# Two mixture-of-experts layers around sparse attention: the first layer's weighting, summing, shared expert and top-4 search rearranged

## Chip, cores and metric

One NeuronCore of one Trainium2 chip runs the whole network as one program. The metric is device time in microseconds; the time before is 1613.37 us, the median of 3 runs (1611.94 to 1616.93).

## The reference, cut to what matters

Four layers follow each other on x of 4 x 1024 tokens by 256 channels, all in float32. Each is `x = layernorm(x + layer(x))`: a state-space mixer, a first mixture of experts (16 experts, 4 per token, plus one shared expert), an attention with a count mask, and a second mixture of experts (16 experts, 2 per token). The part that the change touches is the first mixture:

```python
scores = sigmoid(xt @ gate_w.T)                 # 4096 tokens x 16 experts
_, idx = top_k(scores + gate_b, 4)
w = take_along_axis(scores, idx)                # weights of the four chosen experts
w = w / sum(w) * 2.5
y = sum over chosen e of w_e * ((silu(g) * u) @ w2_e.T),  [g, u] = split(xt @ w13_e.T)
y = y + (silu(g) * u) @ w2_s.T,                 [g, u] = split(xt @ w13_s.T)   # shared expert
```

Each of g and u has 128 channels. Its result goes through the layernorm into the query, key and value projections of the attention, and query and key are rotated (rotary embedding).

## The kernel before, in words

The network is a chain of stages, each a block of five engine programs with a barrier between blocks. Those that matter here:

- **Set-up block** (`network`, L2249 to L2260). SyncE loads the logits, waits for them, then issues the load of x (4 MB) and of the 16 experts' weights w13 (4 MB) and w2 (2 MB), the last two with a rearrangement that cuts them into pieces of 1 KB. The block ends when SyncE has issued the last.
- **dispatch** (L834; `d_` names, called here with K=4). ScalarE takes the sigmoid. VectorE then finds the top 4 of 16 for 32 x 128 tokens in four rounds of whole-array operations of 128 x 512 elements (maximum, compare, break ties, maximum, compare, mask out), works out the four weights per token (slot_w), counts tokens per expert with TensorE's help (pW, pN), gives every expert whole tiles of 128 slots (at most 144 tiles), and works out the expert of each tile (tile_exp) and the slot of each token (slot_of). Then the list is turned round, from slot to token: per tile of tokens VectorE builds two one-hot arrays (oh_lo, oh_hi), ScalarE scales one by the token number (oh_hw), and TensorE multiplies them (pI). The result is slot_tok.
- **experts0** (L694; `e_` names): 144 tiles in a software pipeline of depth 3. POOL copies four columns of slot_tok (L724, once in four tiles) and gathers 128 rows of x1_d for each tile by an indirect DMA (L727) into one of eight buffers xg. TensorE in step s transposes tile s (L755), multiplies tile s-1 by its expert's w13 (L766), transposes the product of tile s-2 (L773), and multiplies tile s-3 by w2 (L780). VectorE copies the transpose (L819) and multiplies silu(g) by u (L825); ScalarE does the silu (L796), the copy of the transpose (L801) and the copy of the result out of PSUM (L806); SyncE stores it in y_d (L735). The expert of a tile is read from tile_exp into registers. Before each four gathers POOL waits on xT_full, TensorE's count of transposed tiles: gathers of tiles s to s+3 overwrite the buffers of tiles s-8 to s-5, and so wait for the transposes of s-5.
- **combine** (L1033; `c_` names), called with first=True: for each of 32 tiles of tokens POOL gathers the four expert rows from y_d into separate buffers (L1101). TensorE, ScalarE and VectorE compute the shared expert of the tile (c_xc, c_pC, c_pH, c_hh, c_pHT, c_pY), VectorE adds it to x (L1193) and adds the four gathered rows, each times its slot_w (L1199), takes mean and variance (L1213, L1217), and normalises (L1143). Then come the transposes (L1290), the projections pQ of query and key (L1299) and pV (L1303), the bias additions on VectorE (L1173, L1176), and the rotary embedding: cosine product on VectorE (L1158), the two sine products on POOL (L1118, L1119), and difference and sum on VectorE (L1164, L1165). 

Order is set by semaphores and by the order of the instructions on each engine; there is no planner.

Of the kernel before, what the change touches and what calls it, by code (L numbers as in the profile page):

```python
# [7 lines left out]
ALU = mybir.AluOpType  # L8
# [7 lines left out]
P = 128  # L16
# [43 lines left out]
def hold(eng, T):  # L60


    eng.sem_inc(T["held"], 1)  # L63
# [377 lines left out]
def mixer_out(nc, T, ctx, sem, x_res, x1, ident, zs, zsil, yz, yn, yrep, w_out, ln_g, ln_b, res, xo, xoT,  # L441
# [18 lines left out]
    with ExitStack() as pctx, nc.Block() as block:  # L460
# [163 lines left out]
        def _(sp):  # L624
# [3 lines left out]
            def body(s, h, q, on):  # L628
                if on(0):
                    sp.wait_ge(xo_done, (s + 3) * GT)  # L630
                    sp.dma_start(T["x1_d"].rearrange("(t p) d -> p t d", p=P)[:, bass.ds(s * GT, GT), :],
                                 xo[:, q * GT:(q + 1) * GT, :]).then_inc(x1_stored[q], 16)
# [61 lines left out]
def experts0(nc, T, n, pre):  # L694
    with ExitStack() as ctx:
# [6 lines left out]
        xg = [sb(f"xg{i}", [P, D]) for i in range(8)]  # L702
# [11 lines left out]
        with ExitStack() as pctx, nc.Block() as block:  # L714
# [17 lines left out]
            def _(sp):  # L732
                def body(s, h, q, on):
                    sp.wait_ge(y_done, s + 3)
# [6 lines left out]
            def _(pe):  # L741
# [7 lines left out]
                def body(s, h, q, on):  # L749
# [24 lines left out]
                    if on(3):  # L774
# [3 lines left out]
                        pe.wait_ge(y_done, t + 1)  # L778
# [5 lines left out]
            def _(act):  # L784
                act.sem_inc(sg_done, 2)
                act.sem_inc(ht_done, 2)
                act.sem_inc(y_done, 2)
                for i in range(2):
                    act.sem_inc(y_stored[i], 16)

                def body(s, h, q, on):
                    if on(1):
# [9 lines left out]
                    if on(3):  # L802
                        t, r = s - 3, (q - 3) % 2
                        act.wait_ge(y_full, t + 3)
                        act.wait_ge(y_stored[r], (h * 2 + (q - 3) // 2 + 1) * 16)
                        act.activation(yo[r][:, :], pY[r][:, 0:D], ACT.Identity).then_inc(y_done, 1)  # L806
                steps(act, n, 3, 4, body)
# [23 lines left out]


# [197 lines left out]


# [1130 lines left out]
def shape_tables():  # L2162

    p, t = np.arange(P), np.arange(NT)
    c32 = np.zeros((P, 224), np.float32)
# [3 lines left out]
    c32[:, 192:224] = BL * p[:, None] + t[None, :] - MID_ID  # L2169
    c16 = np.zeros((P, 4 * SLOTS0 + 2 * P), np.float16)  # L2170
# [6 lines left out]
def network(nc, W):  # L2177

    with ExitStack() as ctx:
# [6 lines left out]
        def dram(name, shape):  # L2186
# [6 lines left out]
        c32 = sb("c32_sb", [P, 224])  # L2193
# [6 lines left out]
            "x1_d": dram("x1_d", [N, D]), "x2_d": dram("x2_d", [N, D]), "x3_d": dram("x3_d", [N, D]),  # L2200
# [11 lines left out]
            "c32": {"rev": c32[:, 0:16], "thr": c32[:, 16:48], "iota": c32[:, 48:192]},  # L2212
# [36 lines left out]
        with nc.Block() as block:  # L2249
# [5 lines left out]
            def _(sp):  # L2255
                sp.dma_start(T["logits"][:, :, :], T["logits_d"].rearrange("(p i) e -> p i e", i=BL)).then_inc(T["logits_in"], 16)
                sp.wait_ge(T["logits_in"], 16)
                sp.dma_start(x[:, :, :], T["x1_d"].rearrange("(p i) d -> p i d", i=BL)).then_inc(T["x1_in"], 16)
# [83 lines left out]
```

## Time and profile before

| What | us |
|---|---|
| Median of 3 runs | 1613.37 |
| Lowest, highest | 1611.94, 1616.93 |
| Span of the profiled execution | 1614.7 |
| PE busy in the span | 999.7 (62%) |
| DVE busy | 998.7 (62%) |
| POOL busy | 705.1 (44%) |
| ACT busy | 515.9 (32%) |

PE is TensorE's matmuls, PEld its weight loads, DVE VectorE, ACT ScalarE, POOL GpSimd, SPq the queue of SyncE. The profiled execution is given by its span alone; the span is 0.08% above the median of the runs, so the two are used as one. No engine is busy throughout: the stages have different limits, and the profile has to be read stage by stage. The rows of a busy matmul include a pipelined end, so the distance between starts is the better measure.

### The profile page before, as it was taken

Reading aid. Unit: us, or ns where it says so; the run is one execution under the profiler, and the core shown is the slowest. Engines: PE = TensorE matmul, PEld = TensorE weight load, DVE = VectorE, ACT = ScalarE, POOL = GpSimd, SP = SyncE. Lnnn points to the kernel's source line nnn. Section 1 sums busy time; section 2 is a strip of 40 time slices with the busy share of each in tenths; the row PEclk is TensorE's granted clock in tenths of the full one; section 3 lists DMA queues with packets and bytes.
Section 4 is the critical chain, followed back from the end, with each engine's and each line's share of the span. In section 5 each row is a group of like instructions: output and inputs, shape, how many; then the busy total and the mean of one; then the engine's idle time right before and its main releaser. Section 6 shows DMA issues by size and latency. Waiting matters only on the chain. (4 is left out here: it accounts for less than half of the span.)

```text
span 1614.7 us, 25482 instructions
## 1 busy us (share of the span) xinstructions
PE 999.7 (62%) x4407; PEld 688.7 (43%) x4408; DVE 998.7 (62%) x2576; ACT 515.9 (32%) x1353; POOL 705.1 (44%) x876
## 2 busy tenths in 40 slices
PE   6989848930599999976767670000195279999200
PEld 2434327930377777743444430000164157777100
DVE  4334426718834444436767689999776857777465
ACT  3655446400544444432111100000064234444100
POOL 0000011100065555537777756709353066665575
PEclk9999968955599999978888895555598589999655
DMA  5000030153045555563232213040056023333244
GB/s 172 1 0 0 0 102 31 56 195 102 3 144 151 149 152 153 141 229 108 83 87 83 75 37 62 0 119 0 16 176 235 0 89 104 105 105 96 82 130 123
DMA packets 115623, 149.13 MB, mean 92 GB/s; under 512 B 29449, under 2 KB 98921, under 8 KB 114678
## 3 DMA queue, kind: packets, MB, share of 16 engines
q1 hardware_dynamic: 95606, 94.07, 18.0%
q0 software_dynamic: 19968, 54.55, 12.6%
q8 instruction: 13, 0.21, 0.1%
q14 instruction: 36, 0.29, 0.1%
HBM read 101.04 MB, written 47.53 MB: 92 GB/s over the span
## 5 line engine op out<-in xcount | busy, mean ns | idle before, releaser
L727 POOL DMA_INDIRECT e_xg<-x_d,e_ix x144 | 137.3, 954 | 64.2 <-issue 34.1
L766 PE MATMUL e_pH<-R,e_xT 128*128 x576 | 151.8, 386 | 6.5 <-issue 6.4
L1101 POOL DMA_INDIRECT R<-y_d,c_ix x128 | 131.2, 1025 | 54.7 <-issue 31.9
L1894 PE MATMUL ao_pT<-ident_sb,ao_oc 128*128 128x128 f32 x64 | 13.7, 301 | 198.7 <-DMA ao_bias<-in_bo 198.7
L825 DVE TENSOR_TENSOR e_hh<-e_sg,e_pH 128x128 f32<-128x128 f32 x144 | 41.5, 288 | 120.7 <-ACT e_sg L796 120.7
L766 PEld LDWEIGHTS e_pH<-R,e_xT 128*128 128x128 f32 x576 | 99.1, 192 | 18.6 <-issue 10.8
L415 POOL TENSOR_TENSOR mx_y_rs<-mx_y_var,half 128x32 f32<-128x32 f32 x1 | 5.4, 5432 | 231.1 <-DVE mx_y_var L406 231.1
L2114 ACT ACTIVATE e_hT<-e_pHT,be,g 128x128 f32<-128x128 f32 x160 | 64.5, 453 | 94.5 <-PE e_pHT L2079 94.5
L1894 PEld LDWEIGHTS ao_pT<-ident_sb,ao_oc 128*128 128x128 f32 x64 | 8.5, 170 | 199.6 <-DMA ao_bias<-in_bo 199.1
L2026 POOL DMA_INDIRECT e_xg<-x_d,e_ix x80 | 80.9, 1011 | 28.4 <-POOL e_ix L2023 16.5
L2070 PE MATMUL e_pH<-R,e_xT 128*128 x320 | 85.2, 390 | 6.4 <-ACT e_xT L2103 5.7
L780 PE MATMUL e_pY<-R,e_hT 128*128 x288 | 87.7, 387 | 0.2
L2087 PE MATMUL e_pY<-R,e_hT 128*128 x320 | 85.4, 389 | 0.7 <-ACT e_hT L2114 0.5
L819 DVE COPY e_xT<-e_pX 128x256 f32<-128x256 f32 x144 | 61.2, 425 | 36.4 <-PE e_pX L755 36.4
L1299 PE MATMUL c_pQ<-w_qkv,R 128*128 128x512 f32 x128 | 75.9, 725 | 1.0 <-DVE R L1173 0.8
L237 PE MATMUL mx_pA<-x,mx_w_in 128*128 x128 | 62.5, 641 | 17.9 <-DMA x<-in_xT 8.9
L1101 POOL DMA_INDIRECT c_yg<-y_d,c_ix x64 | 63.2, 987 | 23.3 <-issue 16.3
L796 ACT ACTIVATE e_sg<-e_pH 128x128 f32<-128x128 f32 x144 | 39.9, 277 | 103.9 <-PE e_pH L766 103.9
L724 POOL COPY e_ix<-slot_tok 128x4 int32 x36 | 6.7, 185 | 149.6 <-PEq L742 113.4
L2032 POOL TENSOR_TENSOR e_rs<-e_var,half 128x1 f32<-128x1 f32 x80 | 51.0, 638 | 44.4 <-DVE e_var L2140 43.8
L806 ACT ACTIVATE e_yo<-e_pY 128x256 f32<-128x256 f32 x144 | 55.2, 383 | 36.0 <-PE e_pY L780 20.3
L1011 PE MATMUL d_pI<-d_oh_hw,d_oh_lo 128*128 128x144 f16 (+1 forms) x192 | 31.9, 290 | 55.5 <-DVE d_oh_lo L990 30.1
(279 smaller groups left out, 2786.8 us busy)
## 6 DMA issues: line engine op xcount, KB each, us to landing
y_d<-e_yo SPq DMA_DIRECT2D x224, 128.0 KB, 1.7
R<-in_W SPq DMA_DIRECT2D x32, 256.0 KB, 2.6
x<-in_xT SPq DMA_DIRECT2D x4, 1024.0 KB, 7.3
x<-in_x SPq DMA_DIRECT2D x1, 4096.0 KB, 14.0
x_d<-mx_work SPq DMA_DIRECT2D x8, 512.0 KB, 3.0
x<-x_d SPq DMA_DIRECT2D x1, 4096.0 KB, 12.7
R<-in_w13T SPq DMA_DIRECT2D x1, 4096.0 KB, 24.3
R<-in_rope SPq DMA_DIRECT2D x4, 1024.0 KB
```

The lines of the kernel that those rows point to most:

```text
L237: mm = pe.matmul(ring[n % 2][:, :], w_in[:, k, m * P:(m + 1) * P], xin[:, k, bass.ds(b * L + g * 512, 512)], start=k == 0, stop=k == KD - 1)
L727: pool.indirect_dma_start(xg[q][:, :], None, T["x1_d"], bass.IndirectOffsetOnAxis(ap=ix[q // 4][:, q % 4:q % 4 + 1], axis=0)).then_inc(x_i ...
L766: mm = pe.matmul(pH[r][:, 0:D], xT[r][:, k, :], w, start=k == 0, stop=k == KD - 1)
L780: pe.matmul(pY[r][:, 0:D], hT[r][:, :], w, start=True, stop=True).then_inc(y_full, 1)
L806: act.activation(yo[r][:, :], pY[r][:, 0:D], ACT.Identity).then_inc(y_done, 1)
L819: dve.tensor_copy(xT[r][:, :, :].rearrange("p k n -> p (k n)"), pX[r][:, 0:D]).then_inc(xT_done, 1)
L1101: pool.indirect_dma_start(yg[q % 4][:, k, :], None, T["y_d"], bass.IndirectOffsetOnAxis(ap=ix[q // 4][:, q % 4, k:k + 1], axis=0)).then_in ...
L1299: mm = pe.matmul(pQ[r][:, :], lhs[r][:, k, :], w[:, k, 0:2 * D], start=k == 0, stop=k == KD - 1)
L2026: pool.indirect_dma_start(xg[q][:, :], None, T["x3_d"], bass.IndirectOffsetOnAxis(ap=ix[q // 4][:, q % 4:q % 4 + 1], axis=0)).then_inc(x_i ...
L2070: mm = pe.matmul(pH[r][:, 0:D], xT[r][:, k, :], row(w1[:, :, k, :], e), start=k == 0, stop=k == KD - 1)
L2087: mm = pe.matmul(pY[r][:, 0:D], hT[r][:, k, :], row(w2[:, :, k, :], e), start=k == 0, stop=k == KD - 1)
L2114: ins = act.activation(hT[r][:, k, :], pHT[r][:, k * P:(k + 1) * P], ACT.Gelu, scale=g1[:, k, bass.ds(e, 1)], bias=be1[:, k, bass.ds(e, 1)])
```

## The change

- **Weights.** dispatch0, a new function, takes the place of dispatch for the first mixture. It computes a dense array comb (128 x 32 x 16) of weights instead of slot_w and stores it in 16 more columns of x1_d, whose rows become 272 elements long. experts0 gathers rows of 272 into xg, and the copy out of PSUM (L806) multiplies by the tile's column of comb, `xg[:, 256 + e]`; ScalarE reads the expert numbers into registers for it.
- **One more wait.** Since xg is now read at the end of a tile's pipeline, POOL waits before each four gathers also for y_done of tile s-5.
- **Sums.** combine0 takes the place of combine: each gather adds its rows to x in the DMA, four per tile, each waiting for the one before of the same tile. The biases go in by a matmul of one row; all rotary products are VectorE's.
- **Shared expert.** It is computed in dispatch0 in 8 groups of 512 tokens, in 10 steps, `shared(0)` to `shared(9)`, five before the one-hot phase and five between chunks of 6 tiles of it.
- **Top 4.** 32 max and 32 match_replace instructions (128 x 20 elements each), and later 32 max for the slots, replace the rounds.
- **Loads.** w13 and w2 are laid out by the host as each partition needs them and are issued inside dispatch0.

```diff
@@ experts0: POOL, SyncE, TensorE, ScalarE @@
-        xg = [sb(f"xg{i}", [P, D]) for i in range(8)]
+        xg = [sb(f"xg{i}", [P, D + E_]) for i in range(8)]
                     if q % 4 == 0:
                         pool.wait_ge(xT_full, s + 4)
+                        pool.wait_ge(y_done, s + 4)
-                    sp.wait_ge(y_done, s + 3)
+                    sp.wait_ge(y_done, s + 9)
-                        pe.wait_ge(y_done, t + 1)
+                        pe.wait_ge(y_done, t + 7)
-                act.sem_inc(y_done, 2)
+                act.sem_inc(y_done, 8)
-                        act.activation(yo[r][:, :], pY[r][:, 0:D], ACT.Identity).then_inc(y_done, 1)
-                steps(act, n, 3, 4, body)
+                        e = experts.of(q, 3)
+                        hold(act, T)
+                        act.activation(yo[r][:, :], pY[r][:, 0:D], ACT.Identity,
+                                       scale=xg[(q - 3) % 8][:, bass.ds(D + e, 1)]).then_inc(y_done, 1)
+                steps(act, n, 3, 8, body)
@@ dispatch0, new @@
+                for t in range(NT):
+                    own.mark(dve.max(top8[:, t, :], work[:, t, :]))
+                own.settle()
+                own.step(dve.memset(top8[:, :, K:8], FAR_BELOW))
+                for t in range(NT):
+                    own.mark(dve.match_replace(left[:, t, :], top8[:, t, :], work[:, t, :], -1e30))
+                own.settle()
+                dve.tensor_tensor(mask[:, :, :], left[:, :, 0:E_], work[:, :, 0:E_], ALU.not_equal).then_inc(mask_done, 1)
...
+                dve.tensor_tensor(comb[:, :, :], sel[:, :, :], bcE(wsum[:, :]), ALU.mult).then_inc(comb_done, 1)
+                add_shared(0)
+                dve.wait_ge(counted, 1)
...
+                def shared(i):
+                    if i < QG:
+                        for half in range(2):
+                            if i + half > 0:
+                                pe.wait_ge(xT_done, 2 * i + half)
+                            for t in range(2):
+                                for k in range(KD):
+                                    mm = pe.transpose(pT[:, (t * KD + k) * P:(t * KD + k + 1) * P],
+                                                      x[:, GT * i + 2 * half + t, k * P:(k + 1) * P], ident[:, :])
+                            mm.then_inc(xT_full, 1)
+                    if 1 <= i <= QG:
+                        g = i - 1
...
+                        for m, acc in enumerate((pG, pU)):
+                            for k in range(KD):
+                                mm = pe.matmul(acc[:, :], T["w13s"][:, k, m * IN0:(m + 1) * IN0],
+                                               xT[g % 2][:, k, :, :].rearrange("p t n -> p (t n)"), start=k == 0, stop=k == KD - 1)
+                        mm.then_inc(h_full, 1)
+                    if i >= 2:
+                        g = i - 2
+                        pe.wait_ge(hT_done, g + 1)
+                        for half in range(2):
...
+                            for t in range(2):
+                                mm = pe.matmul(pY[half][:, t * D:(t + 1) * D],
+                                               hT[g % 2][:, (2 * half + t) * P:(2 * half + t + 1) * P], T["w2s"][:, :],
+                                               start=True, stop=True)
+                            mm.then_inc(y_full, 1)
...
+                for c, tiles in enumerate(chunks):
+                    for t in tiles:
+                        invert(t)
+                    if EARLY + c < QG + 2:
+                        shared(EARLY + c)
@@ combine0, new @@
+                for s in range(NT + 5):
+                    if s % 4 == 0 and s >= 8:
+                        g = s // 4 - 2
+                        pool.wait_ge(var_done, g + 1)
+                        pool.tensor_tensor(rs[g % 2][:, :], var[g % 2][:, :], T["half"][:, 0:4], ALU.pow).then_inc(rs_done, 1)
+                    for k in range(K):
+                        t = s - k
...
+                        if k > 0:
+                            pool.wait_ge(y_in[t % RING], 16 * (K * (t // RING) + k))
+                        pool.indirect_dma_start(x[:, t, :], None, T["y_d"],
+                                                bass.IndirectOffsetOnAxis(ap=T["slot_of"][:, t, k:k + 1], axis=0),
+                                                compute_op=ALU.add).then_inc(y_in[t % RING], 16)
...
+                for s in range(NT + LAG + 2):
+                    if s < NT:
+                        moments(s)
+                    if s == LAG + 2:
+                        dve.wait_ge(T["rope_in"], T["rope_n"])
+                    if s >= LAG + 2:
+                        rotate(s - LAG - 2)
+                    if 0 <= s - LAG < NT:
+                        normalise(s - LAG)
...
+                for t in range(NT + 1):
+                    if t < NT:
+                        pe.wait_ge(xo_done, t + 1)
...
+                            mm = pe.transpose(pX[t % 2][:, k * P:(k + 1) * P], xo[t % 4][:, k * P:(k + 1) * P], ident[:, :])
+                        mm.then_inc(xo_turned, 1)
+                    if t > 0:
+                        u = t - 1
...
+                            pe.matmul(pQ[u % 2][:, :], lhs[u % 2][:, k, :], w[:, k, 0:2 * D], start=k == 0, stop=False)
+                        pe.matmul(pQ[u % 2][:, :], one_row[:, :], bias[:, 0:2 * D], start=False, stop=True).then_inc(qk_full, 1)
@@ network @@
-                sp.dma_start(T["w13"], W["w13T"].rearrange("e (k p) n -> p e k n", p=P)).then_inc(T["w0_in"], 16)
-                sp.dma_start(T["w2"], W["w2T"].rearrange("e p n -> p e n")).then_inc(T["w0_in"], 16)
-        dispatch(nc, T, 4, SLOTS0, True, c32[:, 192:224], "d0_")
+        dispatch0(nc, T, W, c32[:, 192:224], "d0_")
```

In combine0 LAG is 6; `rotate(t)` is a product with the cosines (128 x 512, out of PSUM), two products with the sines (128 x 256, out of PSUM) and an addition (128 x 512).

## Rows read from the trace of the kernel before

**Rows 1.** Windows by stage: us, busy of PE, PEld, DVE, ACT, POOL, granted clock, DMA share, GB/s
```profile
415.00:440.50 25.50, 22.06 (x128) 12.37 (x128) 22.79 (x65) 22.60 (x32) 0.00 (x0) 0.50 0.00 0
440.50:704.30 263.80, 246.26 (x1296) 200.31 (x1296) 102.33 (x288) 120.99 (x433) 144.00 (x180) 0.98 0.50 143
704.30:974.00 269.70, 182.96 (x608) 111.06 (x608) 185.58 (x456) 49.76 (x160) 191.24 (x208) 0.85 0.32 98
```

**Rows 2.** Groups by line in combine: busy, mean ns of one, idle before
```profile
L1101 POOL DMA_INDIRECT R<-y_d,c_ix x128 | 131.2, 1025 | 54.7 <-issue 31.9 <-POOL R L1119 14.2 <-POOL c_ix L1096 7.1
...
L1199 DVE SCALAR_TENSOR_TENSOR c_sm<-R,slot_w,c_sm 128x256 f32<-128x256 f32 x128 | 63.0, 492 | 2.9 <-DMA R<-y_d,c_ix 1.9
...
L1173 DVE TENSOR_TENSOR R<-c_pQ,w_qkv 128x512 f32<-128x512 f32 x32 | 22.1, 690 | 45.6 <-POOL R L1119 44.2 <-DVE R L1158 1.4
...
L1108 POOL TENSOR_TENSOR c_rs<-c_var,half 128x4 f32<-128x4 f32 x8 | 8.4, 1051 | 10.2 <-DVE c_var L1220 10.1
```

**Rows 3.** Timeline of the set-up block and of dispatch: start, us, engine, line
```profile
346.40 17.63 SPq L2260 DMA_DIRECT2D R<-in_w2T  x1
...
364.51 1.28 ACT L887 ACT_TABLE_LOAD   x1 [23.78 <-PEq L2249]
...
385.30 0.69 DVE L931 TENSOR_TENSOR d_mask<-d_cand,d_oh 128x512 f16<-128x512 f32 x1
...
392.54 0.18 DVE L944 TENSOR_SCALAR d_wsum<-d_wsum 128x32 f32<-128x32 f32 x1
...
415.89 22.60 ACT L896 ACTIVATE d_oh_hw<-d_oh_hi,c_sb 128x576 f16<-128x576 f16 x32 [49.45 <-DVE d_oh_hi L993]
...
439.34 0.31 DVE L997 TENSOR_SCALAR slot_tok<-d_pI 128x144 int32<-128x144 f32 x1 [1.86 <-PE d_pI L1011]
```

**Rows 4.** DMA issues: the load of x, KB and median us from issue to landing
```profile
x<-x_d SPq DMA_DIRECT2D x1, 4096.0 KB, 12.7
```

**Rows 5.** Timeline of TensorE late in combine
```profile
941.26 0.44 PE L1290 MATMUL c_pX<-ident_sb,c_xo 128*128 128x128 f32 x2 [1.65 <-DVE c_xo L1143]
...
941.53 1.88 PE L1299 MATMUL c_pQ<-w_qkv,R 128*128 128x512 f32 x4
...
943.25 1.03 PE L1303 MATMUL c_pV<-w_qkv,R 128*128 128x256 f32 x4
```

**Rows 6.** ScalarE copies of 512 elements out of PSUM: ns min/median/max
```profile
L542 ACT ACTIVATE mx_dtl<-mx_pX x16: 592/597/613, 271.5 to 336.2; 128x512 f32<-128x512 f32 x16
```

**Rows 7.** Timeline of experts0 in steady state: eight tiles, and one POOL release
```profile
502.04 0.38 PE L755 MATMUL e_pX<-ident_sb,e_xg 128*128 128x128 f32 x2
...
505.50 0.38 PE L755 MATMUL e_pX<-ident_sb,e_xg 128*128 128x128 f32 x2
...
507.13 0.97 POOL L727 DMA_INDIRECT e_xg<-x_d,e_ix  x1 [0.81 <-POOL e_ix L724]
...
508.32 0.60 PE L780 MATMUL e_pY<-R,e_hT 128*128 x2
...
509.05 0.38 ACT L806 ACTIVATE e_yo<-e_pY 128x256 f32<-128x256 f32 x1 [0.17 <-PE e_pY L780]
...
509.95 0.60 PE L780 MATMUL e_pY<-R,e_hT 128*128 x2
...
515.91 0.27 PE L755 MATMUL e_pX<-ident_sb,e_xg 128*128 128x128 f32 x1
```

**Rows 8.** The gathers of experts0 (L727): us from issue to landing
```profile
DMA to landing us min/median/max: 2.7/3.0/5.9
```

**Rows 9.** Timeline of TensorE in combine after two idle gaps of 3 us
```profile
775.08 0.43 PE L1290 MATMUL c_pX<-ident_sb,c_xo 128*128 128x128 f32 x2 [2.94 <-DVE c_xo L1143]
...
775.35 1.88 PE L1299 MATMUL c_pQ<-w_qkv,R 128*128 128x512 f32 x4
...
845.80 0.69 PE L1290 MATMUL c_pX<-ident_sb,c_xo 128*128 128x128 f32 x2 [3.00 <-DVE c_xo L1143]
...
846.27 3.23 PE L1299 MATMUL c_pQ<-w_qkv,R 128*128 128x512 f32 x4
```

More of the change, by code:

```diff
@@ L630, in body @@
                     sp.wait_ge(xo_done, (s + 3) * GT)
-                    sp.dma_start(T["x1_d"].rearrange("(t p) d -> p t d", p=P)[:, bass.ds(s * GT, GT), :],
+                    sp.dma_start(T["x1_d"].rearrange("(t p) d -> p t d", p=P)[:, bass.ds(s * GT, GT), 0:D],
                                  xo[:, q * GT:(q + 1) * GT, :]).then_inc(x1_stored[q], 16)
@@ L786, in _ @@
                 act.sem_inc(ht_done, 2)
-                act.sem_inc(y_done, 2)
+                act.sem_inc(y_done, 8)
                 for i in range(2):
                     act.sem_inc(y_stored[i], 16)
+                experts = Experts(act, T, n)
                 def body(s, h, q, on):
+                    experts.before(h, q)
+                    experts.after(h, q)
                     if on(1):
@@ L2164, in shape_tables @@
     p, t = np.arange(P), np.arange(NT)
-    c32 = np.zeros((P, 224), np.float32)
+    c32 = np.zeros((P, 226), np.float32)
     c32[:, 0:E_] = E_ - np.arange(E_)
@@ L2169, in shape_tables @@
     c32[:, 192:224] = BL * p[:, None] + t[None, :] - MID_ID
+    c32[:, 224], c32[:, 225] = p, p + P
     c16 = np.zeros((P, 4 * SLOTS0 + 2 * P), np.float16)
@@ L2192, in network @@
         half = sb("half", [P, NT])
-        c32 = sb("c32_sb", [P, 224])
+        c32 = sb("c32_sb", [P, 226])
         c16 = sb("c16_sb", [P, 4 * SLOTS0 + 2 * P], F16)
@@ L2199, in network @@
             "mixed": dram("mixed", [2, N]), "states": dram("states", [N]),
-            "x1_d": dram("x1_d", [N, D]), "x2_d": dram("x2_d", [N, D]), "x3_d": dram("x3_d", [N, D]),
+            "x1_d": dram("x1_d", [N, D + E_]), "x2_d": dram("x2_d", [N, D]), "x3_d": dram("x3_d", [N, D]),
             "y_d": dram("y_d", [SLOTS0 * P, D]),
@@ L2211, in network @@
             "slot_of": sb("slot_of", [P, NT, 4], I32), "slot_w": sb("slot_w", [P, NT, 4]),
-            "c32": {"rev": c32[:, 0:16], "thr": c32[:, 16:48], "iota": c32[:, 48:192]},
+            "c32": {"rev": c32[:, 0:16], "thr": c32[:, 16:48], "iota": c32[:, 48:192], "tile_no": c32[:, 224:226]},
             "c16": {"iota": c16[:, 0:4 * SLOTS0].rearrange("p (n k) -> p n k", k=4),
@@ L2281, in network @@
             x2_rows = T["x2_d"].rearrange("(p i) d -> p i d", i=BL)
-            combine(nc, T, 4, x, lambda s: x2_rows[:, bass.ds(s, 1), :].rearrange("p i d -> p (i d)"), True, "c0_")
+            combine0(nc, T, lambda s: x2_rows[:, s, :], "c0_")
             attend(nc, T, W)
@@ L2320, in layouts @@
         "ln_g": m("ln_g").reshape(CI, P).T, "ln_b": m("ln_b").reshape(CI, P).T, "ident": np.eye(P, dtype=np.float32),
-        "gateT": f("gate_w").T, "gate_b": f("gate_b"), "w13T": f("w13").transpose(0, 2, 1),
-        "w2T": f("w2").transpose(0, 2, 1), "w13s": f("w13_s").T, "w2s": f("w2_s").T,
+        "gateT": f("gate_w").T, "gate_b": f("gate_b"), "w13T": f("w13").transpose(2, 0, 1).reshape(KD, P, E_, 2 * IN0).transpose(1, 2, 0, 3).reshape(P, -1),
+        "w2T": f("w2").transpose(2, 0, 1).reshape(P, -1), "w13s": f("w13_s").T, "w2s": f("w2_s").T,
         "wqkvT": np.concatenate([t("Wq"), t("Wk"), t("Wv")]).T, "bqkv": np.concatenate([t("bq"), t("bk"), t("bv")]),
```

299 lines of the change are left out of this document (297 added, 2 removed).

## The prediction

> **What bounds the kernel now.** The change touches three neighbouring stages, and each has its own limit, so I read windows by stage first [rows 1]. The reader is to see three things. The one-hot half of dispatch keeps ScalarE, VectorE and TensorE equally busy. experts0 lasts 263.8 us, and TensorE is busy for 246.3 of them at a granted clock of 0.98: it is the limit, and POOL has slack. combine lasts 269.7 us; POOL leads with 191.2 busy, TensorE works 183.0 us at a clock of 0.85. Then the groups by line for combine [rows 2]: VectorE idles 45.6 us ahead of the bias addition, nearly all for POOL's sine product, so POOL's in-order mix of gathers and rotary products paces that stage. Then the timeline of dispatch [rows 3]: the barrier holds every engine until SyncE has issued the load of w2, which takes 17.63 us. Last the timeline of one group of tiles in experts0 [rows 7], because the change adds a wait there. The profiled span, 1614.7 us, is 0.1% above the median of 1613.37; I make the sum in differences and add it to the median. A measurement of this kernel can tell about 0.3% (5 us) from no change.
>
> **dispatch0: +15 us.** The barrier no longer waits for the weights, so the sigmoid starts about 17.6 us earlier, near 347 instead of 364.5 [rows 3]. That gain is lost to what is put in. The shared expert can't start before x is there: issued at 345.5, landing after 12.7 us in one run per partition [rows 4]; in 1 KB pieces I take 14, so 359.5. TensorE's work per group of 512 tokens, from the warm durations [rows 5]: eight transposes at 0.22 or less, in two halves with ScalarE's copy of 0.60 [rows 6] between them, 2.3 us; eight matmul passes of 512 columns at 1.72/4 = 0.43 with their end, 3.6; eight of 256 at 0.26, 2.1. That is 8.0 us per step, 64 us in all. The first two steps, partly at the low clock, end at 372. The mask is ready earlier: 64 small max and match_replace instructions at 0.18 to 0.36 each (the lower end is the 128x32 row [rows 3], the upper twice it) plus three whole-array operations at 0.7 put it near 362 to 372. So the new search is hidden behind TensorE and I cost it at nothing; at 0.69 each, the whole-array price, it would end at 394 and cost some 20 us. The third step ends at 380, the chain of counts, about 6 us, at 386, the fourth step at 388, and the slots, 11 us of VectorE with 32 more max, at 399.5; the fifth step fits beside them. Then come 32 tiles of one-hot work. ScalarE paces them at 22.60/32 = 0.70 us [rows 3], but it must finish silu and copy of a shared step before it goes on, so the two alternate: three times 6 x 0.7 + 8.0 = 12.2, then 4.2 + 5.7, 4.2 + 2.1, and 1.4, in all 54.2. slot_tok is ready at 455 instead of 439.7. Bounds: 436 (-4) if ScalarE's and TensorE's parts overlap fully, since 359.5 + 64 + 12 is TensorE's work alone; 470 (+30) with a third of TensorE's work at the low clock or a dear search. The comb store, 4096 pieces of 64 bytes, has some 70 us to land and I cost it at nothing; if that cover went, the block's end would wait for it. So the shared expert, which combine hid under POOL, is now mostly on the path.
>
> **experts0: +124 us.** This is the term that decides. Gathers for tiles s to s+3 overwrite the buffers of s-8 to s-5. Before, they waited for the transposes of s-5, which TensorE makes five steps before it needs tile s. Now they also wait for y_done of s-5, and tile s-5 is multiplied by w2 only in step s-2, last of that step. From there the chain is: matmul end to ScalarE's copy 0.13 (508.92 to 509.05), copy 0.38, ScalarE's extra register work about 0.2 (estimate), release of POOL about 0.25 (505.88 to 506.14, the gather's start less 0.81 and the index copy of 0.18), copy to issue 1.0, landing 2.8 (between the least and the median [rows 8]) [rows 7]. That is 4.76 us, and TensorE has only step s-1 to fill it. The next group's release needs Y of s-1, at the end of step s+2: from 505.50 to 510.55 is 5.05 us for three steps [rows 7]. So a group of four takes 5.05 + 4.76 = 9.8 us, plus 0.4 as the mean share of the register loads that lengthen two steps in eight. Before it took half of 515.91 - 502.04, 6.94 [rows 7]. POOL's own four gathers, 1.25 us apart, fit inside either.
>
> TensorE then idles 3 us in every group. Two such gaps in combine [rows 9]: after 2.94 us the transposes took 0.43 and pQ 1.88, at full clock; after 3.00 us 0.69 and 3.23, at the low one. I take 0.6 us per group for this, near the middle of nothing and 1.35. So 10.8 - 6.94 = 3.9 per group, times 34 (of 36; the first two don't wait) = 131, less 7 for a warm start and for y_d stores that no longer hold ScalarE: +124. Bounds: 87 (landing 2.7, no register work, no clock loss) and 169 (clock loss 1.4, landing 3.4). The multiplication by the weight itself is free: the same ScalarE instruction, with an operand.
>
> **combine0: -28 us.** Before: 704.3 to 974, of which some 267 to the last rotation. POOL loses the two sine products (0.8 each), TensorE the shared expert, VectorE four weighted sums of 0.49. POOL's pace becomes four gathers at 0.95 to 1.03 [rows 2] plus 0.30 of issue, and a quarter of a power (1.05 and its gap): 5.3 to 5.6 us per tile. But another loop is as long. In its step s VectorE rotates tile s-8 and then normalises s-6; TensorE computes pQ of s-8 only after the transpose of s-7, which VectorE normalised at the end of step s-1. So one step is: start of TensorE 0.06, transposes 0.27, pQ 1.72 [rows 5], the bias matmul, two more passes, 0.86, end and release 0.20, cosine product 0.62 (0.69 less overlap [rows 2]), sine products 0.84, wait 0.05, addition 0.61, normalisation 0.40: 5.63 us. It also governs the tail, eight steps in which POOL has nothing left. VectorE reaches its ninth step at about 57 us (42 gathers at 1.28, landing 2.9) and ends it at 60, then 31 x 5.63 = 175 and 3 more: 239 against 267. An accumulating gather has no row here. Its nearest is the plain one [rows 2], and I take that. Bounds: -60, if the loop hides and only POOL's 170 us and a tail of 35 count; +55, if an adding gather takes 1.8 us instead of 1.3 (128 x 0.5 = 64, of which the present slack takes 9). Each add waits for the former of its tile, five gathers earlier, 6.3 us against a landing of 3: hidden.
>
> **Sum.** 15 + 124 - 28 = +111, so 1724 us.
>
> **Rivals.**
> *The clock falls in every group* (0.13). For it: the second gap of [rows 9] and a clock of 0.85 in combine, with TensorE busy 68% of the time; against it: the first gap. A cold pQ takes 3.23 to 3.62 against 1.88, 1.7 times or more, so three cold steps add 0.7 x 5.05 = 3.5 per group instead of 0.6: 34 x 2.9 = 99 at worst. I name 1790, with part of each step recovered. The Trainium skill speaks here against the change: "TensorE: Matmul & The Clock Gate", section on HAM oscillation, tells of a kernel whose DMA wait in every round let the clock fall, so that each round started cold. By that rule the sum would be 1724 + 99 = 1823.
>
> *Adding gathers are dear* (0.10): POOL at over 1.4 us per gather binds combine0. For it, nothing but the missing row; 1724 + 55 + 28 = 1807 at the bound, 1775 in the middle.
>
> *dispatch0 overlaps and the loop of combine0 hides* (0.09): 1724 - 19 - 32 = 1673. For it: the parts sit on different engines.
>
> *The release doesn't bind* (0.07), the one that ends on the other side. Place: the added wait on y_done. If tile s's gather were early enough all the same, experts0 would stay at 6.94 per group and the sum is 15 - 28 - 3 = -16: 1597. It decides at an excess of 13/34 = 0.4 us per group; below it the kernel is faster. Against it: TensorE's step s-1 gives 1.6 us and the least landing alone is 2.7. It would need xg to be read earlier than I read in the code, or both other stages at their best bound and the excess under 2.
>
> That the change doesn't do what it says shows in one piece: the new search should save VectorE's time but nothing of the stage.
>
> **Numbers.** Forecast 0.61, 1690 to 1765 alone. The range of eight in ten takes in most of the dear cases and the cheap one: 1655 to 1800. Slower: 0.61 + 0.13 + 0.10 + 0.09 = 0.93, of which 0.02 go to a near cancelling of the terms, same; faster 0.07.
>
> **What would show it.** Right: experts0 near 370 to 390 us, TensorE waiting about 3 us for the gather once in four tiles, POOL's index copy waiting for e_yo; slot_tok about 110 us after the logits; 5.6 us from rotation to rotation in combine0, with VectorE waiting for pQ. Wrong: experts0 under 280 us (the release is hidden), gathers with the add over 1.3 us, a clock under 0.8 in experts0, or VectorE's search ending after TensorE's first two steps.

## The result and the profile after

| | Median, us | Runs |
|---|---|---|
| Kernel before, measured beside it | 1612.65 | 4 (1611.21 to 1616.93) |
| Changed kernel | 1902.43 | 4 (1897.98 to 1907.68) |

The ratio is 1.179, with a 95% interval of 1.176 to 1.182: +290 us, against a forecast of +111 and a range that ended at +187. The two profiled spans, 1896.2 and 1614.7, differ by 281.5 us. To place them I cut both at the same events: first index copy of experts0, first gather of the combining stage, first product of the attention. The windows of the changed kernel (us; busy time of PE, PEld, DVE, ACT, POOL; granted clock; DMA share; GB/s), to be held against [rows 1]:

```profile
450.60:938.10 487.50, 343.70 (x1296) 259.64 (x1296) 102.52 (x289) 135.76 (x432) 144.00 (x181) 0.76 0.28 80
938.10:1258.70 320.60, 205.83 (x448) 86.28 (x448) 96.90 (x232) 24.54 (x65) 207.58 (x136) 0.69 0.45 81
```

Cut at the same events, the kernel before has 440.5, 705.4 (its first gather of combine) and 974.1:

| Stretch | Before | After | Difference | Forecast |
|---|---|---|---|---|
| Up to the first index copy of experts0 | 440.5 | 450.6 | +10.1 | +15 |
| experts0 | 264.9 | 487.5 | +222.6 | +124 |
| Combining stage | 268.7 | 320.6 | +51.9 | -28 |
| What follows | | | -3.1 | 0 |

The experts0 window can be read by itself. TensorE does the same 1296 matmuls, but they take 97 us more, since the granted clock is 0.76 instead of 0.98. The rest, 125 us, is idle time (143.8 us of the window, where it was 18.6). The groups by line of the whole kernel name the idle time (busy, mean ns of one, idle before and what ended it):

```profile
L756 PE MATMUL e_pX<-ident_sb,e_xg 128*128 128x128 f32 x288 | 74.5, 351 | 129.2 <-DMA e_xg<-x_d,e_ix 128.7
...
L725 POOL COPY e_ix<-slot_tok 128x4 int32 x36 | 6.6, 184 | 271.6 <-issue 262.6
```

The transposes wait 128.7 us for the gather, and POOL, which issues it, stands 262.6 us ahead of its index copies with nothing that the profile shows: it waits for a semaphore, y_done. One cycle in the timeline (start, us, engine, line), which answers to [rows 7]:

```profile
906.14 0.68 PE L756 MATMUL e_pX<-ident_sb,e_xg 128*128 128x128 f32 x2 [4.04 <-DMA e_xg<-x_d,e_ix]
...
907.45 2.07 PE L767 MATMUL e_pH<-R,e_xT 128*128 x4 [0.63 <-DVE e_xT L826]
...
913.09 1.03 PE L767 MATMUL e_pH<-R,e_xT 128*128 x4
...
914.06 0.60 PE L781 MATMUL e_pY<-R,e_hT 128*128 x2
...
915.02 0.48 ACT L812 ACTIVATE e_yo<-e_pY,e_xg 128x256 f32<-128x256 f32 x1 [0.42 <-PE e_pY L781]
...
915.72 0.18 POOL L725 COPY e_ix<-slot_tok 128x4 int32 x1 [8.47 <-issue]
...
916.72 0.97 POOL L728 DMA_INDIRECT e_xg<-x_d,e_ix  x1 [0.81 <-POOL e_ix L725]
...
920.45 0.69 PE L756 MATMUL e_pX<-ident_sb,e_xg 128*128 128x128 f32 x2 [4.16 <-DMA e_xg<-x_d,e_ix]
```

Three steps, from the first transpose to the end of the matmul that releases, 914.66, take 8.52 us: the first is at the low clock (its four matmuls take 2.07, where the warm ones at 913.09 take 1.03) and the second still in part. Then the chain from that end over ScalarE, POOL and the DMA to the next transpose takes 5.79 us. The sum is 14.3 us, with TensorE idle for 4.2 of it, and this is the longest group of the stage. Over the 34 groups that wait, the mean is 13.5 us: 8.2 for the three steps and 5.25 for the chain, with TensorE idle for 3.6. The forecast was 10.8.

The combining stage, groups by line, to be held against [rows 2]:

```profile
L1337 POOL DMA_INDIRECT x<-y_d,slot_of x128 | 199.1, 1555 | 61.6 <-issue 36.9 <-POOLq L714 16.6 <-DMA x<-y_d,slot_of 8.0
L1417 PE MATMUL c_pQ<-w_qkv,R 128*128 128x512 f32 x128 | 94.9, 885 | 0.0
...
L1367 DVE TENSOR_TENSOR R<-c_pQ,R 128x512 f32<-128x512 f32 x32 | 22.1, 691 | 53.3 <-PE c_pQ L1418 53.0
...
L1348 DVE BATCH_NORM_STATS2 c_st<-x 128x6 f32<-128x256 f32 x32 | 13.7, 427 | 165.6 <-DMA x<-y_d,slot_of 165.6
```

A gather that adds keeps POOL 1555 ns, half as long again as the plain one of [rows 2] (1025), and VectorE waits 165.6 us for its data. Its other wait, 53 us for pQ, is the second limit: after the last gather, at 1188.1, another 70.6 us pass, one tile in about 7.2 us. The timeline of one tile in that tail:

```profile
1213.03 0.69 PE L1409 MATMUL c_pX<-ident_sb,c_xo 128*128 128x128 f32 x2 [0.88 <-DVE c_xo L1359]
1213.51 3.08 PE L1417 MATMUL c_pQ<-w_qkv,R 128*128 128x512 f32 x4
...
1217.68 0.69 DVE L1367 TENSOR_TENSOR R<-c_pQ,R 128x512 f32<-128x512 f32 x1 [4.71 <-PE c_pQ L1418]
...
1220.21 0.44 PE L1409 MATMUL c_pX<-ident_sb,c_xo 128*128 128x128 f32 x2 [0.88 <-DVE c_xo L1359]
```

This is the loop of the prediction, transposes to pQ to rotation to normalisation to transposes, with pQ at the low clock (3.08, not 1.72). One turn takes 7.18 us here, where 5.63 was forecast.

### The profile page after: what moved, and what is told of

Same layout as the page of the kernel before. It is cut to its first block and busy times, and to the rows that moved or that the text cites. A ratio compares the mean times of both kernels' runs of the same rounds, so it can differ in the third digit from the quotient of the medians.

```text
span 1896.2 us, 24342 instructions
## 1 busy us (share of the span) xinstructions
PE 1175.9 (62%) x4443; PEld 758.3 (40%) x4444; DVE 901.8 (48%) x2461; ACT 523.5 (28%) x1289; POOL 731.7 (39%) x812
## 5 line engine op out<-in xcount | busy, mean ns | idle before, releaser
L1337 POOL DMA_INDIRECT x<-y_d,slot_of x128 | 199.1, 1555 | 61.6 <-issue 36.9
L767 PE MATMUL e_pH<-R,e_xT 128*128 x576 | 211.1, 505 | 11.1 <-DVE e_xT L826 11.0
L756 PE MATMUL e_pX<-ident_sb,e_xg 128*128 128x128 f32 x288 | 74.5, 351 | 129.2 <-DMA e_xg<-x_d,e_ix 128.7
L767 PEld LDWEIGHTS e_pH<-R,e_xT 128*128 128x128 f32 x576 | 133.6, 257 | 36.1 <-issue 18.0
L756 PEld LDWEIGHTS e_pX<-ident_sb,e_xg 128*128 128x128 f32 x288 | 47.2, 179 | 161.3 <-issue 81.0
L725 POOL COPY e_ix<-slot_tok 128x4 int32 x36 | 6.6, 184 | 271.6 <-issue 262.6
L781 PE MATMUL e_pY<-R,e_hT 128*128 x288 | 104.4, 450 | 0.2 <-ACT e_hT L805 0.2
L1417 PE MATMUL c_pQ<-w_qkv,R 128*128 128x512 f32 x128 | 94.9, 885 | 0.0
L1409 PE MATMUL c_pX<-ident_sb,c_xo 128*128 128x128 f32 x64 | 19.7, 405 | 118.2 <-DVE c_xo L1359 118.1
L1348 DVE BATCH_NORM_STATS2 c_st<-x 128x6 f32<-128x256 f32 x32 | 13.7, 427 | 165.6 <-DMA x<-y_d,slot_of 165.6
L812 ACT ACTIVATE e_yo<-e_pY,e_xg 128x256 f32<-128x256 f32 x144 | 68.2, 474 | 82.9 <-PE e_pY L781 82.0
L2477 PE MATMUL e_pH<-R,e_xT 128*128 x320 | 85.3, 390 | 6.9 <-ACT e_xT L2510 6.2
L2494 PE MATMUL e_pY<-R,e_hT 128*128 x320 | 85.1, 389 | 0.9 <-ACT e_hT L2521 0.6
```

The costliest lines, as they stand in the source:

```text
L756: mm = pe.transpose(pX[q % 2][:, k * P:(k + 1) * P], xg[q][:, k * P:(k + 1) * P], ident[:, :])
L767: mm = pe.matmul(pH[r][:, 0:D], xT[r][:, k, :], w, start=k == 0, stop=k == KD - 1)
L781: pe.matmul(pY[r][:, 0:D], hT[r][:, :], w, start=True, stop=True).then_inc(y_full, 1)
L812: act.activation(yo[r][:, :], pY[r][:, 0:D], ACT.Identity, scale=xg[(q - 3) % 8][:, bass.ds(D + e, 1)]).then_inc(y_done, 1)
L1337: pool.indirect_dma_start(x[:, t, :], None, T["y_d"], bass.IndirectOffsetOnAxis(ap=T["slot_of"][:, t, k:k + 1], axis=0), compute_op=ALU.ad ...
L1417: pe.matmul(pQ[u % 2][:, :], lhs[u % 2][:, k, :], w[:, k, 0:2 * D], start=k == 0, stop=False)
```

## Experiments

Theory: the added wait on y_done makes a loop through POOL and the DMA, and that loop's gaps drop the clock; in the combining stage the adding gathers and the loop around pQ are slow. Rivals: the stages are longer by the work that was added (ScalarE's registers and operand, the wider gathers), or the low clock is a consequence and costs nothing by itself. The loads alone and the last combined kernel were run four times; every other experiment is a single run, so its differences of some 5 us say nothing.

**The wait alone, in the kernel before.** POOL waits for y_done too, and nothing else is changed (the counter's offsets are shifted by 6 everywhere):

```diff
                         pool.wait_ge(xT_full, s + 4)
+                        pool.wait_ge(y_done, s + 4)
...
-                act.sem_inc(y_done, 2)
+                act.sem_inc(y_done, 8)
```

> The kernel before with one thing added: POOL waits before each four gathers of experts0 also for y_done of the tile five back (the counter starts at 8 instead of 2); rows stay 256 wide, no weights, no registers on ScalarE. Theory (the buffers' release, and the clock that falls in the gap, are the whole loss of experts0): the stage goes from 264 us to 470 to 490, the total to 1820 to 1840, groups of four at 13 to 14 us and a granted clock of 0.75 to 0.80. Rival (ScalarE's registers and the scaled copy, or the rows of 272, make the loss): the stage stays under 300 us and the total under 1650.

Measured: 1803.97 us against 1614.13, and experts0 451.5 us.

```profile
441.00:892.50 451.50, 318.64 (x1297) 243.58 (x1297) 102.52 (x288) 125.31 (x434) 144.17 (x182) 0.82 0.29 84
```

One wait costs 187 us in experts0, 84% of that stage's loss: 72 us are TensorE's own work at a clock of 0.82, the rest its idle time, nearly all ahead of the gathers. The theory had said more, 470 to 490 us for the stage at 0.75 to 0.80, and missed by 18 us: one wait is most of the loss and not the whole. What the changed kernel loses beyond it is 36 us, 1.0 us per waiting group. Of this 0.4 us are ScalarE's longer part (it starts its copy 0.36 us after TensorE's end instead of 0.04, and the copy takes 0.47 instead of 0.38); the other 0.6 us stand in TensorE's three steps, at a clock of 0.76 instead of 0.82. No run takes these two apart.

**The wait taken out of the changed kernel.** VectorE copies the 16 weight columns of a tile into a buffer of their own, right after it has copied the transpose; ScalarE scales from there, and POOL waits for that copy:

```diff
-                        pool.wait_ge(y_done, s + 4)
+                        pool.wait_ge(cw_done, s + 4)
...
-                                       scale=xg[(q - 3) % 8][:, bass.ds(D + e, 1)])
+                                       scale=cw[(q - 3) % 8][:, bass.ds(e, 1)])
...
+                        dve.wait_ge(y_done, t + 1)
+                        dve.tensor_copy(cw[q][:, :], xg[q][:, D:D + E_]).then_inc(cw_done, 1)
```

> The changed kernel, but VectorE copies the 16 weight columns of each gathered tile into a small buffer of its own, behind the copy of the transpose, and POOL's release waits for that copy instead of y_done; everything else stays. Theory (the release decides): experts0 falls from 487 to 265 to 280 us with a clock above 0.95, total 1680 to 1700. Rival (272-wide rows, or ScalarE's registers and scale, cost the time): experts0 stays above 350 us and the total above 1760.

Measured: 1688.41 us.

```profile
454.00:725.20 271.20, 248.73 (x1296) 199.96 (x1296) 116.66 (x433) 126.89 (x432) 143.98 (x180) 0.98 0.53 144
```

experts0 falls from 487.5 to 271.2 us, 6 above the kernel before, though every gather is still 272 wide and ScalarE still reads registers and scales. So the work that was added costs 6 us when it is not in the loop; with the release waiting for the end of each tile's pipeline, the same work and the wait cost 223. The rival of added work falls.

**The wait kept, the clock kept up.** TensorE runs six matmuls that nobody reads, of 384 columns, into unused PSUM columns ahead of its wait for each group's first tile:

```diff
+                        if q % 4 == 0:
+                            for _ in range(6):
+                                pe.matmul(pHT[q % 2][:, P:512], ident[:, :], w13[:, 0, 0:2, :].rearrange("p k n -> p (k n)")[:, 0:384],
+                                          start=True, stop=True)
                         pe.wait_ge(x_in[q], (h + 1) * 16)
```

> The changed kernel with six dummy matmuls (384 columns, into an unused part of PSUM) ahead of TensorE's wait for the first gather of each four in experts0: they fill some 4 us of the idle gap. Theory (about half of the loss is the low clock after the gap): groups go from 13.6 to 11.0 to 11.8 us, experts0 from 487 to 400 to 425 us, total 1820 to 1840, although TensorE does more. Rival (only the length of the wait counts, the clock is a symptom): experts0 stays at 480 us or longer, total 1900 to 1930.

Measured: 1831.34 us. Window of experts0, and the group by line of the added matmuls (the trace has two records for each, 12 per group of tiles):

```profile
457.40:869.60 412.20, 390.20 (x1728) 280.79 (x1728) 102.55 (x289) 132.86 (x432) 143.99 (x181) 0.99 0.34 95
```

```profile
L755 PE MATMUL e_pHT<-R,ident_sb 128*128 128x384 f32 x432 | 147.0, 491 | 1.6 <-PEq L892 1.6
```

With 147.0 us of useless work the stage is 75 us shorter: the real work is back at 390.2 - 147.0 = 243 us. The low clock therefore costs at least 75 of the 222.6 us; the other 147, at most, are the loop at full clock, 4.3 us per waiting group where the forecast's 10.2 - 6.94 had 3.3. The rival that the low clock costs nothing falls.

**Plain gathers in the changed kernel.** The four gathers of a tile overwrite x instead of adding; the four rows are not summed.

```diff
-                                                bass.IndirectOffsetOnAxis(ap=T["slot_of"][:, t, k:k + 1], axis=0),
-                                                compute_op=ALU.add).then_inc(y_in[t % RING], 16)
+                                                bass.IndirectOffsetOnAxis(ap=T["slot_of"][:, t, k:k + 1], axis=0)).then_inc(y_in[t % RING], 16)
```

> The changed kernel with plain gathers in combine0 in the place of adding ones, same buffers and waits; the expert outputs are thus not summed into x. Theory (the add in the DMA costs POOL 0.6 us per gather, and POOL binds the stage until its last gather): a gather takes 0.95 to 1.03 us, POOL is through in 170 to 180 us instead of 250, and the stage falls from 322 to 240 to 260 us; total 1825 to 1845. Rival (VectorE's and TensorE's loop at a low clock binds, 7 us per tile whatever POOL does): the stage stays above 290 us, total above 1870.

Measured: 1864.9 us, combining stage 283.5.

```profile
L1337 POOL DMA_INDIRECT x<-y_d,slot_of x128 | 124.4, 972 | 62.0 <-issue 37.0 <-POOLq L714 16.5 <-DMA x<-y_d,slot_of 8.5
L1416 PE MATMUL c_pQ<-w_qkv,R 128*128 128x512 f32 x128 | 92.5, 866 | 0.0
```

The add costs 583 ns of POOL per gather, 74.7 us of busy time, but only 37 us of the stage: with the gathers done earlier, the loop around pQ (866 ns, a clock of 0.73) takes over. 283.5 lies between the two theories, so neither was enough alone.

**Sums on VectorE.** On the kernel with copied weights, plain gathers go into four buffers of their own and VectorE adds the rows with three additions. That is the reference's result again:

```diff
+                    own.step(dve.tensor_tensor(y[:, 0:2 * D], y[:, 0:2 * D], y[:, 2 * D:4 * D], ALU.add))
+                    own.step(dve.tensor_tensor(y[:, 0:D], y[:, 0:D], y[:, D:2 * D], ALU.add))
+                    dve.tensor_tensor(x[:, t, :], x[:, t, :], y[:, 0:D], ALU.add).then_inc(summed, 1)
```

> The changed kernel with the weight columns copied out (as a_cw) and, in combine0, plain gathers into four buffers of a tile and three additions on VectorE (512, 256 and 256 elements). Theory (POOL's adding gathers and the loop of VectorE and TensorE share the loss of combine0): gathers at 0.95 to 1.03 us, the stage from 322 to 265 to 285 us, because the loop still binds at 6.5 to 7 us per tile; total 1630 to 1655. Rival (the loop was only slow because tiles came late): the stage at 235 to 250 us, total 1600 to 1620.

Measured: 1639.58 us against 1617.4; combining stage 265.8 at a clock of 0.77, with 84.7 us of VectorE's time spent waiting for pQ.

**Bias matmuls over 128 rows.** The bias is broadcast to 128 rows and multiplied by 1/128, so that the matmul fills the array's rows:

```diff
-        bias = T["w_qkv"][0:1, n_w:n_w + 3 * D]
+        bias = T["w_qkv"][:, n_w:n_w + 3 * D]
...
-                dve.memset(one_row[:, :], 1.0).then_inc(one_done, 1)
+                dve.memset(one_row[:, :], 1.0 / P).then_inc(one_done, 1)
```

> As a_cw_sum, but the bias matmuls of combine0 read 128 rows (the bias broadcast, the other operand filled with 1/128) instead of one row: the same number and length of instructions. Theory (the low clock of combine0, 0.73 at 88% busy against 0.85 at 68% before, goes with the one-row matmuls): clock above 0.85 in that stage, 20 to 35 us less than a_cw_sum. Rival (the clock falls in the gaps of the loop, whatever the rows): clock and time as a_cw_sum within 5 us.

Measured: 1593.41 us; the stage is 229.4 us at a clock of 0.88, pQ 607 ns instead of 831.

I read this as the one-row matmuls holding the clock down, and tried the same edit in the changed kernel itself:

> The changed kernel with one edit in combine0: the two bias matmuls of a tile read the bias broadcast over 128 rows, with 1/128 as the operand, instead of one row. The result is the same sum. Everything else, the adding gathers too, is as in the change. Theory A, the one-row matmuls hold the clock down in combine0 whatever paces it: granted clock there from 0.69 to 0.80 or more, pQ from 885 ns to about 650, the tail after the last gather from 70 us to about 52 (as with the same edit beside plain gathers), so combine0 from 320.6 us to 295 to 303 and the kernel at 1872 to 1885. Theory B, the slow adding gathers leave TensorE waiting and this lowers the clock: clock at most 0.74, combine0 at 312 or more, kernel 1890 or more. experts0 stays at 487 in both.

Measured: 1893.45 us, stage 306.7 us, clock 0.81, pQ 679 ns. The clock and pQ came as theory A had them; the stage missed its 295 to 303 by 4 us, and POOL's adding gathers still take 251 us of it. The whole kernel, at 1893, is in theory B's range (1890 or more); it began experts0 7 us later than the changed kernel did, ahead of the edit, and without that it would stand just above theory A's 1872 to 1885. So the clock speaks for A, and the times for neither.

**Rotation one step later.** VectorE rotates tile s-9 instead of s-8, so pQ has a whole step more:

```diff
-                    if s >= LAG + 2:
-                        rotate(s - LAG - 2)
+                    if s >= LAG + 3:
+                        rotate(s - LAG - 3)
```

It ran on the sums-on-VectorE kernel with one-row matmuls, on the same with 128 rows, and on the changed kernel:

> The kernel with the copied weights and the sums on VectorE, with the rotation of a tile one step later, so that pQ of a tile no longer stands between two steps of VectorE; the one-row bias matmuls stay. Its combine0 is 265.8 us at clock 0.77, with 84.7 us of VectorE waiting for pQ. Theory A, the loop of VectorE and TensorE turns a slow pQ into time: without it VectorE's 144 us and POOL's 5.4 us per tile set the stage, the wait for pQ falls under 45 us and combine0 to 235 to 250 although the clock stays under 0.82. Theory B, TensorE at the low clock is itself the limit (191.6 us busy of 265.8, 6.0 us per tile): the wait for pQ stays over 70 us and combine0 at 258 to 270.

> Both repairs of combine0 on the kernel with the copied weights and sums on VectorE: bias matmuls over 128 rows (alone: combine0 229.4 us, 47.0 us of waiting for pQ) and the rotation one step later. Theory A, what is left of the loop still costs: combine0 212 to 224 us, kernel 1575 to 1588, 0.975 to 0.985 of the kernel before. Theory B, at the higher clock POOL's gathers pace the stage (176 us from first to last) and the later rotation only adds a step of 5 us to the tail: combine0 229 to 236, kernel 1593 to 1600, 0.985 to 0.992.

> The changed kernel with one edit in combine0: VectorE rotates a tile one step later, so that pQ of a tile no longer stands between two of its steps. The adding gathers and the one-row bias matmuls stay. POOL issues adding gathers for 250 of the 320.6 us of combine0, and 70 us come after the last of them. Theory A, the loop of VectorE and TensorE, which took 50.8 us out of the kernel with plain gathers, sets the changed kernel's tail and its clock too: the tail falls from 70 us to 47 to 55, the granted clock rises from 0.69 to 0.75 or more, combine0 to 297 to 307, the kernel to 1875 to 1888. Theory B, TensorE, short of work behind the slow gathers, stays at the low clock and the later rotation only adds a step to the tail: clock at most 0.71, combine0 at 318 or more, kernel 1895 or more.

| Kernel | Stage, us | Clock | Kernel, us |
|---|---|---|---|
| Sums on VectorE | 265.8 | 0.77 | 1639.58 |
| ... 128 rows | 229.4 | 0.88 | 1593.41 |
| ... rotation later, one row | 215.0 | 0.86 | 1583.9 |
| ... both | 210.5 | 0.88 | 1579.57 |
| Changed kernel | 320.6 | 0.69 | 1902.43 |
| ... 128 rows | 306.7 | 0.81 | 1893.45 |
| ... rotation later | 300.8 | 0.72 | 1880.65 |

Windows of 50 us in the middle of the stage, for the first, the second and the third kernel of the table, overturn my reading of the 128 rows:

```profile
850.00:900.00 50.00, 43.17 (x104) 18.88 (x104) 33.12 (x77) 5.75 (x15) 31.67 (x32) 0.83 0.33 98
...
830.00:880.00 50.00, 38.79 (x126) 21.35 (x126) 39.67 (x92) 6.79 (x18) 39.37 (x38) 1.00 0.40 119
...
850.00:900.00 50.00, 48.01 (x135) 20.59 (x134) 42.90 (x96) 7.60 (x20) 35.95 (x37) 0.97 0.41 121
```

With the one-row matmuls in place, TensorE runs at 0.97 once VectorE no longer waits on it and it hardly waits on VectorE. So one-row matmuls do not hold the clock down whatever surrounds them: they did so in the stage where TensorE stood idle once per tile. Nor does the idle time do it alone: with 128 rows and the rotation where it was, so the loop still closed, TensorE is busy for only 38.8 of 50 us and has its full clock. In these kernels the clock was low where both came together, and taking away either one raised it. Opening the loop takes 51 us off the stage, filling the rows 36, both 55: they are two handles on the same loss. Theory A of the later rotation named the loop but expected 235 to 250 us and a clock under 0.82; it gave 215 and 0.86. That loop and clock feed each other, a slow pQ lengthening the loop and the loop's gap lowering the clock, fits this and is my reading; no run shows the order. With the loop open the 128 rows are worth 4.5 us, which single runs can't tell from nothing. In the changed kernel the same edit takes 20 us, nearly all from the tail (70.6 to 51.3 us). There the clock rose from 0.85 to 1.00; over the whole stage it hardly moves, 0.69 to 0.72 and not the 0.75 that theory A asked for, since ahead of the tail the tiles still come late: VectorE waits 177 us for the adding gathers.

The combined kernel (copied weights, sums on VectorE, 128 rows, rotation later) beats the kernel before too: 1579.57 us (1575.04 to 1583.52) against 1617.52, ratio 0.977, 95% interval 0.975 to 0.980. Its profile, against that of the kernel before, says where: experts0 +8 us, dispatch +11, combining stage -58.

**Loads alone, and no shared expert.** The first puts only the new layout and issue of w13 and w2 into the kernel before; the second leaves the shared expert out of the changed kernel, so its result lacks that part.

```diff
-                sp.dma_start(T["w13"], W["w13T"].rearrange("e (k p) n -> p e k n", p=P)).then_inc(T["w0_in"], 16)
-                sp.dma_start(T["w2"], W["w2T"].rearrange("e p n -> p e n")).then_inc(T["w0_in"], 16)
...
+                    sp.dma_start(T["w13"].rearrange("p e k n -> p (e k n)"), W["w13T"]).then_inc(T["w0_in"], 16)
+                    sp.dma_start(T["w2"].rearrange("p e n -> p (e n)"), W["w2T"]).then_inc(T["w0_in"], 16)
```

> The kernel before with the loads alone changed: w13 and w2 laid out by partition on the host and issued inside dispatch. Theory: the barrier goes 17 us earlier and all of it reaches the end: 1594 to 1600. Rival (the next stage waits for the weights or the x load instead): within 5 us of 1613.

```diff
-    QG = NT // GT
+    QG = 0
...
-                dve.wait_ge(y_added, 2 * QG)
```

> The changed kernel with the shared expert left out of dispatch0 and nowhere computed. Theory (it lies on the path of dispatch0, TensorE binding): slot_tok comes 108 us after the load of x in the changed kernel and 50 to 65 us after it here, total 1850 to 1862. Rival (it is hidden, the chain of small VectorE work binds): slot_tok within 10 us of the changed kernel's 108, total above 1890.

Measured: the loads give 1597.42 against 1617.4, ratio 0.988 (0.985 to 0.990), a small gain but clear of noise, with slot_tok at 420.7 instead of 439.3. Without the shared expert the changed kernel takes 1833.84; slot_tok, in row form (first and last start), moves from 449.4 to 396.4:

```profile
L1027 DVE TENSOR_SCALAR slot_tok<-d_pI x1: 308/308/308, 396.4 to 396.4; 128x144 int32<-128x144 f32 x1
```

From the issue of x to slot_tok it is 54.2 us without and 108.4 with, so the shared expert lies on the path with 54 us. The total, 1833.84, is below the 1850 to 1862 of the theory: besides the 53 us at slot_tok, experts0 is 11 us shorter here (476.8 us), and no run shows why.

## Why the prediction was wrong, point by point

**dispatch0, +15: it held.** Measured +10.1. The parts: slot_tok comes 19 us earlier by the loads alone, 24 us earlier again without the shared expert and with the new search, and the shared expert costs 53. The mask came far earlier than my 362 to 372: the 32 max instructions take 2.67 us together, and a match_replace 0.16 after a load of 0.08, so that the last operation on the mask began at 352.8. It was hidden, as predicted. The search isn't worth nothing everywhere, though: from the issue of x to slot_tok takes 75.7 us with the old dispatch and the new loads, and 54.2 with dispatch0 and no shared expert. Of these 21.5 us, which the shared expert's position hides, 10 are gained by the time that the mask starts; the rest is the shorter chain behind it.

**experts0, +124: the mechanism held, and two of its terms failed.** Place, owner and order of the wait were as said, a gap once in four tiles, and the wait alone reproduced most of it. The step that failed is "I take 0.6 us per group for this". Over the 34 groups that wait, three steps take 8.2 us on average instead of 5.05 + 0.4 + 0.6 = 6.05, 2.2 us too little per group or 73 us in all. With the clock kept up by the added matmuls the three steps take 5.8, so the low clock is worth about 2.4 us per group, four times my 0.6. The second is the chain of 4.76 us, which took 5.25 on average, 17 us in all: 0.4 of the difference is the gather, seen by TensorE 3.2 us after its start where I had taken 2.8, and 0.1 is ScalarE's copy, 474 ns with the scale operand against 383, which I had called free. Together 13.5 against 10.8. The remaining 7 us of the 99 are the deduction for a warm start and for y_d stores, of which nothing came. The stage's upper bound, 169, held a clock loss of 1.4 us (by its own terms it comes out near 172), and 223 lies beyond it. What misled me was [rows 9]: I took two gaps of 3 us, one warm and one cold, as a fair coin and put the value between. Those were single gaps in a stage; here the gap was 3.6 on average, longer than the 3 I had priced, and came every 13 to 14 us.

**combine0, -28: wrong in sign.** "An accumulating gather has no row here. Its nearest is the plain one, and I take that." It took 1.55 us instead of 0.95 to 1.03, with its issue 1.85, just over the upper bound of 1.8 and far from the value I took; without the add the stage is 37 us shorter. The loop I had found and ordered rightly, but priced with pQ at 1.72, its warm duration, though the combining stage of the kernel before had a clock of 0.85 [rows 1] and the change made TensorE's work smaller and its waits longer. In the tail it ran 7.18, not 5.63. With plain gathers the stage still took 283.5 us against the 239 that I had for it, so of the 82 us above that 239 some 37 are the add, and some 44 are there without it, which the experiments with the later rotation put on the loop and its clock. The upper bound has a slip besides: 128 x 0.5 less 9 = 55 is what dear gathers add to the forecast's 239, and I wrote it as a change from the kernel before. By its own terms that bound is 294 us, or +27, and the rival "adding gathers are dear" ends at 1779 and not at 1807.

**The rivals.** Two of them happened together: the clock falls in every group (0.13) and adding gathers are dear (0.10). I had priced them at up to +99 and +83 over the forecast, one at a time, and let the range end near either. They sit in different stages and don't exclude each other. Both at their bounds as written give 1724 + 99 + 83 = 1906, close to what came, and that is luck: with the slip put right it is 1724 + 99 + 55 = 1878. The 99 was for the clock alone, where the chain and the missing 7 us took a part of it, and the 83 was for gathers alone, where the slow loop took more than half. The 0.61 for a forecast in which neither happens, and a range without both, were the error of the sum. "The release doesn't bind" did not happen; made to happen by the copied columns, it gave 1688 rather than 1597, since the combining stage was not the one I had priced.

**The rule beside the first rival.** Right after the gap of the group shown, matmuls took 2.07 us where warm ones took 1.03, and the granted clock of the stage was 0.76. The Trainium skill describes this in "TensorE: Matmul & The Clock Gate", section on HAM oscillation, of a kernel that waited for a DMA in each round; the trace agrees. The estimate of 1823 that the prediction set beside that rule was nearer to the result than the forecast, and was low since it held only one of the two stages.

**What would show it wrong**, a clock under 0.8 in experts0 and adding gathers over 1.3 us, both came, at 0.76 and 1.55 us; the signs were chosen well and weighted too lightly.

## What to carry to other kernels

When a buffer gets a later reader, follow the chain from its last read back to the next write of it, and compare it with the work that TensorE has left in that time; if it's longer, copy the few columns that are read late, as here for 6 us instead of 223. In a loop that makes TensorE wait once per round, work out the sum at both levels of its clock and let the range reach the low one; a mean of a cold and a warm row is the time of neither. Which level such a loop gets has to be measured: experts0 with the wait ran at 0.76, and the combining stage with its loop closed ran in its middle at 0.83 with one-row bias matmuls and at 1.00 with 128-row ones. Rivals that sit in different stages can happen together, so their prices are to be added before a range is closed.

## What the runs showed of the hardware beyond that

The adding gather of 128 rows of 1 KB kept POOL 1528 to 1907 ns (median 1546), against 942 to 1446 (median 948) for the plain one, and landed 3.8 us after issue against 2.8. Useless matmuls paid: 147 us of them took 75 us off the stage. And removing a wait of one step between VectorE and TensorE raised the clock of a stage from 0.77 to 0.86 without touching its matmuls.
